# One strided subtraction at the head of GpSimd's LayerNorm round, FP4 of the last stage from x3 minus its mean, and another order on all engines

**Profile.** How to read it: one execution, slowest core, us unless ns; L and a number is a source line. 1 busy time by engine, 2 the same in 40 slices (tenths; PEclk the granted TensorE clock), 3 DMA queues, 4 the chain that set the end, 5 groups by cost and what they waited for, 6 DMA issues and landing times.

```text
span 241.4 us, 4844 instructions
## 1 busy us (share of the span) xinstructions
PE 193.0 (80%) x1019; PEld 141.7 (59%) x1019; DVE 200.1 (83%) x790; ACT 175.4 (73%) x520; POOL 170.2 (70%) x422
## 2 busy tenths in 40 slices
PE   0774979989999999978774988888888888867563
PEld 0564857767776777656542654656666666555342
DVE  5388999999998999996556489999999999999770
ACT  4692576679998888656786879888888888765441
POOL 4204144387789777999999888888888888888311
PEclk9998595999999999997999579999999999997997
DMA  6999989400000000000000000000000000000000
GB/s 184 354 337 319 333 284 316 141 1 3 0 0 5 0 0 1 4 0 0 1 0 4 1 0 1 11 15 11 12 12 15 11 12 13 11 12 12 11 15 22
DMA packets 11149, 15.01 MB, mean 62 GB/s; under 512 B 1520, under 2 KB 6128, under 8 KB 10992
## 3 DMA queue, kind: packets, MB, share of 16 engines
q1 hardware_dynamic: 10688, 14.65, 18.8%
q10 hardware_dynamic: 432, 0.05, 0.1%
HBM read 13.65 MB, written 1.05 MB: 61 GB/s over the span
## 4 chain that ended last, share of the span: by engine, by line
POOL 26%; DVE 21%; PE 21%; issue 17%; ACT 11%; POOLq 1%; DMA 1%; ACTq 0%; DVEq 0%
POOL ln L334 6%; PE Y L661 4%; PE S L653 3%; DVE y L924 3%; PE S L787 2%; POOL ln L330 2%; ACT xxT L575 2%; POOL ln L345 2%; DVE x_all L919 2%; POOL top L374 2%; ACT xh L470 2%; PE S L772 2%; PE S L817 2%; PE M L718 2%; PE M L795 2%
## 5 line engine op out<-in xcount | busy, mean ns | idle before, releaser
L661 PE MATMUL Y<-vblk,w 128*128 128x72 f32 x256 | 37.0, 293 | 2.8 <-DVE w L1044 2.7
L661 PEld LDWEIGHTS Y<-vblk,w 128*128 128x128 f32 x256 | 33.4, 205 | 5.2 <-DVE w L1044 5.0
L653 PE MATMUL S<-qexp,kexp 128*128 128x128 f32 (+1 forms) x128 | 31.2, 375 | 5.9 <-ACT qexp L487 4.9
L653 PEld LDWEIGHTS S<-qexp,kexp 128*128 128x128 f32 x128 | 26.0, 219 | 15.2 <-issue 9.0
L924 DVE SCALAR_TENSOR_TENSOR y<-S,kneg,rab 128x256 f32<-128x256 f32 x64 | 23.6, 412 | 4.9 <-PE S L653 4.5
L919 DVE SCALAR_TENSOR_TENSOR x_all<-M,wf,x_all 128x128 f32<-128x128 f32 x64 | 21.8, 341 | 3.7 <-POOL wf L384 3.2
L345 POOL TENSOR_TENSOR ln<-ln,neghalf 128x1 f32<-128x1 f32 x32 | 20.4, 637 | 2.5
L529 ACT ACTIVATE ex<-y 128x768 f32<-128x768 f32 x16 | 13.5, 844 | 10.0 <-issue 6.4
L515 ACT ACTIVATE part<-M,wf 128x128 f32<-128x128 f32 x64 | 18.2, 368 | 1.3 <-PE M L718 1.1
L334 POOL TENSOR_TENSOR ln<-ln,neghalf 128x3 f32<-128x3 f32 x20 | 17.7, 885 | 1.7
L718 PE MATMUL M<-weT,xT 128*128 128x512 f32 x32 | 18.2, 654 | 0.0
(11 more groups left out here) (162 smaller groups left out, 627.6 us busy)
## 6 DMA issues: line engine op xcount, KB each, us to landing
vblk<-in_values SPq DMA_DIRECT2D x16, 288.0 KB, 4.3
kexp<-in_keys SPq DMA_DIRECT2D x16, 256.0 KB, 4.0
kT_all<-in_ctxT SPq DMA_DIRECT2D x1, 1024.0 KB, 7.4
out_x<-out_s SPq DMA_DIRECT2D x16, 64.0 KB, 1.6
x_all<-in_x SPq DMA_DIRECT2D x1, 768.0 KB, 8.2
w<-in_ffn_w SPq DMA_DIRECT2D x1, 576.0 KB, 7.3
weT<-in_expertT SPq DMA_DIRECT2D x1, 512.0 KB, 6.1
x_all<-in_x SPq DMA_DIRECT2D x1, 192.0 KB, 3.5
```

The source lines that it names most:

```text
L653: mm = pe.matmul(S[:, b, c0:c0 + G * n], kexp[:, t, 2 * b + half, :], qexp[:, p, :, SEQ * b + q0:SEQ * b + q0 + n], start=True, stop=True)
L661: mm = pe.matmul(Y[:, c], w[:, p, half, g, :], vblk[:, t, half, g, :], start=(half == 0), stop=(half == 1), skip_group_check=True)
```

**Starting point.**

- time, median of 3 (lowest to highest): 244.58 us (242.79 to 246.43)
- the profiled execution: time, span: 243.24 us, 241.4 us
- mean granted TensorE clock: 0.929
- busy: PE, DVE, ACT, POOL: 80%, 83%, 73%, 70%
- the chain that ended last, by engine: POOL 26%, DVE 21%, PE 21%, issue 17%, ACT 11%
- GpSimd rounds of the second pass (L334): 20, the first at 98.3 us, the last at 219.0 us

**Reference program.**

```python
x = x + tanh(g_xattn[0]) * softplus_attention(ctx, ctx, layernorm(x), mask, rel_bias)   # 16 heads
x = x + tanh(g_ffn[0])   * moe(layernorm(x), gate_w, expert_w)                          # 8 experts, top 2
x = x + tanh(g_xattn[1]) * L1_xattn(layernorm(x), ctx, ctx, W1, b1, W2, b2, gamma, beta)
x = x + tanh(g_ffn[1])   * L1_ffn(layernorm(x), w_gate, w_up, w_down)

def L1_xattn(Q, K, V, ...):
    att = softmax(Q @ K.T / sqrt(128)); X = ln(Q + att @ V)       # eps 1e-6
    return ln(relu(X @ W1 + b1) @ W2 + b2 + X)

def fp4(x):                       # blocks of 16 along the last dim
    scale = max(max(abs(block)) / 6, 1e-12); xn = block / scale
    return nearest_grid_value(xn) * scale       # grid 0, .5, 1, 1.5, 2, 3, 4, 6

def L1_ffn(x, ...):
    h = silu(fp4(x) @ fp4(w_gate).T) * (fp4(x) @ fp4(w_up).T)
    return fp4(h) @ fp4(w_down).T
```

**Patch.** The round's tables become `mvR` and `lnR`, laid out so that one subtraction with strided operands gives both minus the mean and variance plus epsilon: each row of `mvR` is [0, mean, variance, minus epsilon]. VectorE writes the epsilon that follows the softmax sum (ScalarE did it with a Square). The FP4 part takes its blocks from `v` = x3 minus its mean; the factor (variance + eps)^-0.5 is multiplied into the 8 block scales of a row instead. All four engines get other places and partly other step numbers, and the second pass ends one step earlier.

```diff
-        FIRST2, LAST2 = -8, TILES - 1 + 3
+        FIRST2, LAST2 = -9, TILES - 1 + 2
-        AHEAD_A, AHEAD_B, AHEAD_C = 7, 4, 3
+        AHEAD_A, AHEAD_B, AHEAD_C = 8, 4, 3
...
 GpSimd, second pass: the round
-                    variances(mv[1], ln[1], s % 2, slice(1, 4), sig["ve2"], epsR[:, s % 2])
-                    pool.wait_ge(sig["ve2"], 2 * r + 2)
-                    rstds(ln[1], s % 2, slice(1, 4), sig["rstd2"])
+                    stats, norms = mvR[:, s % 2, 1:4], lnR[:, s % 2, 1:4]
+                    pool.tensor_tensor(norms[:, :, 0:2], stats[:, :, 0:4:2], stats[:, :, 1:4:2], ALU.subtract).then_inc(sig["ve2"], 1)
+                    pool.wait_ge(sig["ve2"], r + 1)
+                    pool.tensor_tensor(norms[:, :, 2], norms[:, :, 1], neghalf[:, 0:3], ALU.pow).then_inc(sig["rstd2"], 1)
                     pool.wait_ge(sig["rstd2"], r + 1)
-                    shifts(ln[1], s % 2, slice(1, 4), sig["nmr2"])
+                    pool.tensor_tensor(norms[:, :, 3], norms[:, :, 0], norms[:, :, 2], ALU.mult).then_inc(sig["nmr2"], 1)
...
 GpSimd: the FP4 input
-                for t, p in tile(s + 2):
-                    row_norm(mv[1], ln[1], p, 0, t, "ve3", "rstd3", "nmr3")
-                    unscaled(vq[:, p, :], vn[:, p, :], vs[:, p, 1, :], sig["v_xq"])
+                for t, p in tile(s + 3):
+                    pool.tensor_scalar(lnD[:, p, 0:1], mvD[:, p, 0:1], -1.0, None, ALU.mult).then_inc(sig["nmr3"], 1)
...
+                    pool.tensor_tensor(lnD[:, p, 1:2], mvD[:, p, 1:2], eps[:, 0:1], ALU.add).then_inc(sig["ve3"], 1)
+                    pool.wait_ge(sig["ve3"], t + 1)
+                    pool.tensor_tensor(lnD[:, p, 2:3], lnD[:, p, 1:2], neghalf[:, 0:1], ALU.pow).then_inc(sig["rstd3"], 1)
...
+                for t, p in tile(s + 2):
+                    pool.tensor_scalar(vs[:, p, 3, :], vs[:, p, 1, :], lnD[:, p, 2:3], None, ALU.mult).then_inc(sig["v_sm"], 1)
+                    pool.wait_ge(sig["v_sm"], t + 1)
+                    unscaled(vq[:, p, :], vn[:, p, :], vs[:, p, 3, :], sig["v_xq"])
...
 ScalarE, second pass
-                yield 0.14
-                for t, p in tile(s + 2):
-                    normed(zh[:, p, :], S[:, (1, 3)[p], 0:D], ln[1], (t - AHEAD_C) % 2, 3, sig["zh_ready"])
-                yield 0.29
-                for t, p in tile(s + 1):
-                    act.activation(vm[:, p, :], vn[:, p, :], ACT.Abs, scale=ROUND).then_inc(sig["v_abs"], 1)
-                yield 0.33
-                for t, p in tile(s + 3):
-                    normed(xh[:, p, :], S[:, 2, 384:512], ln[1], (t - AHEAD_B) % 2, 2, sig["xh_ready"])
+                yield 0.34
+                for t, p in tile(s + 3):
+                    round_normed(zh[:, p, :], S[:, (1, 3)[p], 0:D], t - AHEAD_C, 3, sig["zh_ready"])
+                yield 0.57
+                for t, p in tile(s + 4):
+                    round_normed(xh[:, p, :], S[:, 2, 384:512], t - AHEAD_B, 2, sig["xh_ready"])
...
-                    normed(v[:, p, :], x_all[:, t, :], ln[1], p, 0, sig["v_ready"])
+                    act.activation(v[:, p, :], x_all[:, t, :], ACT.Identity, bias=lnD[:, p, 0:1]).then_inc(sig["v_ready"], 1)
+                yield 1.00
+                for t, p in tile(s + 3):
+                    act.activation(vm[:, p, :], vn[:, p, :], ACT.Abs, scale=ROUND).then_inc(sig["v_abs"], 1)
...
-                    act.activation(epsR[:, (t - AHEAD_B) % 2, 2:3], soft[:, p, 1:2], ACT.Square, scale=1e-3).then_inc(sig["epsB_ready"], 1)
...
 VectorE, second pass
+                    dve.tensor_scalar(mvR[:, (t - AHEAD_B) % 2, 2, 3:4], soft[:, p, 1:2], -1e-6, soft[:, p, 1:2], ALU.mult, ALU.mult)\
+                        .then_inc(sig["epsB_ready"], 1)
```

More of the change, by code:

```diff
@@ L489, in step1 @@
                     last.then_inc(sig["qexp_saved"], 1)
[L490 to L496, removed]
-                for t, p in tile(s + 1):
[L498 to L501, removed]
+                yield 0.07
+                for t, p in tile(s + 1):
+                    act.wait_ge(sig["normT_ready"], t + 1)
+                    if from_(t, 2):
+                        act.wait_ge(sig["moe0_ready"], t - 1)
+                        act.wait_ge(sig["moe1_ready"], t - 1)
+                    act.activation(xT[:, p, :], S[:, 3, 0:P], ACT.Copy).then_inc(sig["xT_saved"], 1)
+                yield 0.07
+                for t, p in tile(s - 1):
+                    act.wait_ge(sig["wf_ready"], t + 1)
+                    act.wait_ge(sig["moe1_ready"], t + 1)
+                    freed(act, sig["pairs_ready"], t, 2)
+                    for e in range(DVE_E, E):
+                        last = act.activation(part[:, p, e - DVE_E, :], M1[:, (e - 4) * D:(e - 3) * D], ACT.Copy, scale=wf[:, p, e:e + 1])
+                    last.then_inc(sig["part_ready"], 1)
+                yield 0.21
                 for t, p in tile(s + 6):
@@ L508, in step1 @@
                                    bias=lnQ[:, 3, t:t + 1]).then_inc(sig["q_ready"], 1)
[L509 to L524, removed]
+                yield 0.77
                 for t, p in tile(s + 4):
@@ L529, in step1 @@
                     act.activation(ex[:, p], y[:, p], ACT.Exp).then_inc(sig["exp_done"], 1)
-                yield 1.00
+                yield 0.87
+                for t, p in tile(s + 1):
+                    act.wait_ge(sig["max_ready"], t + 1)
+                    freed(act, sig["u2_ready"], t, 2)
+                    freed(act, sig["d_ready"], t, 2)
+                    act.activation(top[:, p, 1:2], m8[:, p, 0:1], ACT.Exp, scale=-1.0, bias=m8[:, p, 1:2]).then_inc(sig["e2_ready"], 1)
+                yield 0.97
                 for t, p in tile(s + 4):
@@ L533, in step1 @@
                     act.activation(ex[:, p], ex[:, p], ACT.Ln, bias=1.0).then_inc(sig["ln_done"], 1)
+                yield 0.97
+                for t, p in tile(s + 2):
+                    act.wait_ge(sig["nmr1"], t + 1)
+                    freed(act, sig["normT_ready"], t, 2)
+                    normed(xn[:, p, :], x_all[:, t, :], ln[0], p, 1, sig["xn_ready"])
                 yield 2.0
@@ L548, in step2 @@
             def step2(s):
-                yield 0.05
-                for t, p in tile(s + 4):
+                yield 0.23
+                for t, p in tile(s + 1):
+                    act.wait_ge(sig["gate_ready"], t + 1)
+                    freed(act, sig["a_ready"], t, 2)
+                    act.activation(th[:, p, :], Y[:, 0:FF], ACT.Tanh, scale=0.5).then_inc(sig["th_ready"], 1)
+                yield 0.34
+                for t, p in tile(s + 5):
                     act.wait_ge(sig["prT_ready"], t + 1)
@@ L591, in step2 @@
                     act.activation(q2T[:, p, :], T[:, 0:P], ACT.Copy).then_inc(sig["q2T_saved"], 1)
-                yield 0.46
-                for t, p in tile(s + 3):
+                yield 0.97
+                for t, p in tile(s + 7):
+                    act.wait_ge(sig["nmr2"], round_of(t - AHEAD_A) + 1)
+                    freed(act, sig["q2s_ready"], t, 2)
+                    round_normed(q2[:, p, :], x_all[:, t, :], t - AHEAD_A, 1, sig["q2_ready"])
+                yield 0.97
+                for t, p in tile(s + 4):
                     if at(t, 0):
@@ L665, in step1 @@
             def step1(s):
-                yield 0.26
-                for t, p in tile(s - 1):
+                yield 0.12
+                for t, p in tile(s):
+                    if at(t, 0):
+                        pe.wait_ge(sig["gatew_in"], 16)
+                    pe.wait_ge(sig["xT_saved"], t + 1)
+                    pe.matmul(S[:, 3, P:P + E], xT[:, p, :], gateT[:], start=True, stop=True).then_inc(sig["logits_ready"], 1)
+                yield 0.12
+                for t, p in tile(s + 4):
+                    pe.wait_ge(keys_in[p], 8 * (t - p) + 16)
+                    pe.wait_ge(sig["qexp_saved"], t + 1)
+                    freed(pe, sig["y0_ready"], t, 1)
+                    scores_of(t, p, 0)
@@ new lines, in step1 @@
+                yield 0.19
+                for t, p in tile(s + 2):
+                    pe.wait_ge(sig["w_ready"], t + 1)
+                    pe.wait_ge(values_in[p], 8 * (t - p) + 16)
+                    freed(pe, sig["o_ready"], 2 * t, 1)
+                    if at(t, 0):
+                        pe.wait_ge(sig["w_zeroed"], 2)
+                    values_of(t, p, (0, 1))
+                yield 0.35
+                for t, p in tile(s + 5):
+                    pe.wait_ge(sig["q_ready"], t + 1)
+                    freed(pe, sig["qexp_saved"], t, 1)
+                    pe.transpose(S[:, 2, 0:P], q[:, p, :], ident[:]).then_inc(sig["queryT_ready"], 1)
@@ new lines, in step1 @@
+                yield 0.60
+                for t, p in tile(s + 2):
+                    values_of(t, p, (2, 3)).then_inc(sig["pv_ready"], 1)
+                yield 0.75
+                for t, p in tile(s + 4):
+                    freed(pe, sig["y1_ready"], t, 1)
```

(161 more changed lines are left out.)

412 lines of the change are left out of this document (142 added, 270 removed).

**Predicted.** The prediction took the second pass's loop of waits to bind, VectorE half a microsecond behind. 244.6 us less 3.4 us over some 14 steps and 2 us at the end gave 239.2 us; predicted 239, range 233 to 246 us.

**Effect.** Run time went up by 6.2%.

The changed kernel takes 260.14 us (median of 5 runs, 259.37 to 264.98) beside 244.89 us for the kernel before: a ratio of 1.062, 95% interval 1.057 to 1.067. It is slower by 15 us. A second set of runs of the same kernel, taken with the last experiments, gave 259.03 us (ratio 1.060, 1.054 to 1.066).

What follows compares the result with a forecast made beforehand.

Steps and rivals of the forecast that it cites:

- The loop of before binds, and it loses 0.5 us: Second pass: a 6.19 us step bound by round, xh, xxT, matmuls, statistics; removing L331 (0.22) and vm (0.30) gives 5.7 us.
- the one sentence on the other side: In-order engine waiting for a piece now too early: 0.4 us in each of 14 steps, about 250 us; slower over 2%: 0.14.
- the sum: Whole kernel: 244.6 - 3.4 (second-pass steps) - 2 (end) = 239.2 us, with the first pass staying as it is.
- About 2 us at the end: Last tile's path: the 0.71 us power leaves the way from x3 to FP4, pipeline a step shorter; about 2 us saved together.
- 0.24 us forecast: Second pass: a step of 5.95 us expected, 0.24 us less than before.
- 3.4 over fourteen: Second pass: 0.24 us less a step over some 14 steps, 3.4 us saved.
- 0.17 us for the epsilon product: VectorE in the second pass: the added epsilon product costs about 0.17 us, so it needs 5.9 us a step.
- GpSimd's sum stays about level: GpSimd in the second pass, 5.4 us a step: an operation leaves the round, one on the block scales comes.

**Why the prediction was wrong.**

I forecast 239 us, a gain of 5.4 us, in a range of 233 to 246 us; measured were 260.1 us, against 244.9 before. The main cause of the slowdown is the new order of the engines' programs: with the new operations in the old order the kernel took 240.7 us (ratio 0.983, 0.977 to 0.990), and the order puts 19.5 us on top of that. Moving four pieces of the new order (the block maxima of v, q2T, hq, and z with hid) brought the kernel to 251.7 us, so some 8 of the 19.5 us are traced to these pieces by runs.

- **"The loop of before binds, and it loses 0.5 us": another loop binds the changed kernel.** I followed the loop of before (round, xh, xxT, two matmuls, statistics, round) and expected a step of 5.95 us. The changed kernel's step is 6.98 us, because it is bound by another loop that its order closes. GpSimd's x3 releases v, VectorE takes the block maxima of v ahead of the last aggregations, the next round waits for those, and zg and x3 stand behind that round. With the maxima of v, and the block scales and inverse made of them, moved behind the aggregations and nothing else changed, the step was 6.63 us and the kernel 256.1 us. This is the step of the prediction that failed: I subtracted from a loop without asking whether the new places close a longer one. I also priced it with the durations of the old order. On the new loop the power took 1.26 us, not 0.87, the round's subtraction 0.45, not 0.20, and minus the mean 0.52, not 0.22, because in the new places they meet VectorE's operations. That is 0.9 us of the 6.96; an estimate without it is 6.0 us, no more than the old step. Moving the maxima also gave back part of these lengthenings, so no run says how much of the 0.8 us is the loop and how much is the longer operations in it. In the one sentence on the other side I had named just this, block maxima behind v, but sized it at 0.4 us a step; measured were 7.0 - 6.2 = 0.8 us, 9.3 us over twelve steps.
- **The woven stretch was left out of the sum.** I looked at the first pass and at the second pass alone. Between 100 and 140 us, where they mostly run woven, VectorE was busy 22.9 of 40 us in the changed kernel (14.10 + 8.78), and 26.3 in the kernel before. Up to the zg of tile 3 (GpSimd's product ahead of x3, once a tile) the changed kernel lost 5.7 us. Two waits of its order account for most of it. ScalarE's q2T stood behind xn and kept TensorE 2.79 us; with it alone moved forward the kernel took 256.9 us, and zg of tile 3 came at 149.8 us, not 152.0. The experts' matmuls of 128x512 stood on TensorE between the scores and z, inside the round's loop; with z and hid moved forward as well, tile 3 came at 147.0 us, and the ratio fell from 1.038 to 1.026, some 3 us, with intervals that overlap.
- **"About 2 us at the end": wrong sign.** From the last zg to the end the changed kernel takes 21.7 us, the kernel before 20.5 us. The power did leave the way: v starts 2.23 us after zg, not 3.57, and the last tile's hq starts 13.9 us after it, not 14.5. Behind that the gain is lost again. The last transposes of hq start 1.1 us after hq is done, because TensorE waits for the output of the tile ahead, whose hqT now stands behind the last tile's hm on ScalarE; before, they started at once. This is read from the timelines; no run moved that piece. The new operations in the old order took 22.1 us there, so the operations alone gained nothing at the end either.
- **The operations gain, but not where the sum has it.** The new operations in the old order took the kernel down by 1.7% (ratio 0.983), some 4 us, near the 5.4 us of the forecast, and in part that is luck. The step fell by 0.12 us (6.21 to 6.09), not by the 0.24 us forecast, and so gave 1.5 us over twelve steps where I had 3.4 over fourteen; vm had kept its old place between zh and xh in that run. I charged VectorE with 0.17 us for the epsilon product; it took 0.20 us.
- **"GpSimd's sum stays about level": wrong by a little.** GpSimd is busy 18.58 of 20 us of the second pass with the new operations in the old order, against 17.50 before, some 0.2 us more in a step.
- **Not settled.** With the loop over v cut, a step is 6.55 to 6.65 us, where the old order has 6.1. VectorE is then busy 19.0 of 20 us, or some 6.2 us a step, where it was 5.6 with the new operations in the old order. Moving GpSimd's long product off VectorE's small scale operation shortened that operation from 0.68 to 0.18 us, but the kernel got no faster (ratio 1.038 with and without). Its chain of waits then closes over two steps, 13.12 us, through vq, TensorE, z, VectorE and GpSimd, so a further loop may hold the step; no run cuts it. Spreading VectorE's dependent operations closed a new loop and took 274.4 us. So some 7 us of the order's cost are located, in those steps (79.8 against 73.1 us for twelve), but not explained; a further 1.7 us lie ahead of tile 3 (147.0 against 145.3) and 1.1 at the end.

**What to carry to other kernels.**

In a software pipeline of in-order engines, a piece that moves across another adds an edge to the graph of waits. Before pricing what a change removes, walk each loop through the new order: for every piece that waits for another engine, ask what stands behind it on its own queue and who waits for that. Price operations and order apart, by putting the new operations in the old places. And give the stretch where two passes overlap a term of its own; there, a copy of 0.26 us in the wrong place held up TensorE for ten times its length.

**What the runs showed of the hardware that was not expected.**

**GpSimd and VectorE lengthen each other's small operations, in both directions.** In the changed kernel GpSimd's product by -1 on 128x1 (minus the mean, L458) took 0.48 to 0.52 us in 12 of 16 tiles of its first profile and 0.22 us in the other four. In all 12 it began while VectorE was in a scalar_tensor_tensor with two inputs in SBUF (hn from hh_ and hs), in none of the four. The round's power took 1.25 us where it began as such an operation ran, 0.87 us otherwise, and its subtraction 0.45 us against 0.20. Timelines of the changed kernel on GpSimd and VectorE:

```profile
191.80 1.26 POOL L426 TENSOR_TENSOR lnR<-lnR,neghalf 128x3 f32<-128x3 f32 x1
```

```profile
191.61 0.29 DVE L895 SCALAR_TENSOR_TENSOR vn<-vm,vn 128x128 f32<-128x128 f32 x1
191.82 0.52 DVE L900 SCALAR_TENSOR_TENSOR hn<-hm,hn 128x352 f32<-128x352 f32 x1
```

The other way round, VectorE's tensor_scalar on 128x22 took 0.68 us when it began during GpSimd's product of 128x352, not 0.15. The Trainium skill, page "GPSIMD Engine Reference", section "Key points", says that GpSimd shares its SBUF interfaces with VectorE, with contention from VectorE's instructions in a 2-port mode or with two SBUF inputs. The trace agrees: 0.52 against 0.22 us. An order thus changes durations too, and a duration taken from one order is no constant of the next.

**TensorE's clock after the wait.** In the changed kernel TensorE was busy 2.21 of the 5 us from 103 us on, and then ran at 0.57 of its clock, mostly at 1.2 GHz:

```profile
103.00:108.00 5.00, 2.21 (x18) 1.99 (x18) 2.75 (x17) 2.81 (x6) 4.59 (x12) 1.00 0.00 0
108.00:112.00 4.00, 4.00 (x13) 2.31 (x12) 3.21 (x13) 2.52 (x10) 3.01 (x6) 0.57 0.00 0
```

With four pieces of the order moved (v's block maxima and hq later, q2T and z with hid earlier) it was busy 3.77 of those 5 us and kept its full clock:

```profile
103.00:108.00 5.00, 3.77 (x26) 2.81 (x25) 4.82 (x24) 3.28 (x9) 4.58 (x11) 1.00 0.00 0
108.00:112.00 4.00, 3.94 (x29) 3.08 (x28) 2.89 (x17) 2.64 (x12) 3.65 (x10) 1.00 0.00 0
```

The experts' second pair of matmuls of 128x512 took 1.92 us in the one kernel (from 108.90 us) and 1.03 us in the other (from 107.86 us). With q2T alone moved TensorE was busy 3.40 of the 5 us and kept its full clock in the next 4 too. The Trainium skill, page "TensorE: Matmul & The Clock Gate", section "What's actually happening", says that the clock is throttled by default and that activity releases it; the two pairs of rows agree.
